# Interleaved position blocks and a wider low-part product in the mixing matmuls of a two-layer FFN kernel

### Which function is being tuned?

```python
h = gelu(embedding @ W0 + b0); h = gelu(h @ W1 + b1)
att = softmax(h @ W2 + b2)                         # (64, 8)
agg_w = einsum('bk,koi->boi', att, weight[..., 0]) # a 64x64 mixing matrix per batch
agg_b = att @ bias_k
out = einsum('boi,bih->boh', agg_w, x) + agg_b[:, :, None]
# L0_ffn: xf = out as rows of 1024
h = layernorm(xf @ gw1.T + gb1); gates = relu(h) @ gw2.T + gb2   # top 2 of 8, with a capacity
main = xf @ weight.T
lora = sum over e of ((xf @ lora_A[e]) * w[:, e]) @ lora_B[e] / 16
x = x + main + lora
# second layer: a grouped convolution over 9 positions, then a feed-forward layer with attention-like
# weights over 8 experts
```

### Which lines change?

The 1024 positions are divided into the 8 blocks in another way. Before, block j held positions 128 j to 128 j + 127; now it holds positions j, j + 8, j + 16, and so on. So the stationary operand of a mixing matmul is now read from `part_h` or `part_l` with a distance of 8 elements (32 bytes) between its columns, and the host lays `w0` out to match; the shape of `w0` in HBM and its DMAs are as before. Besides, the low-part mixing matmul now multiplies by both parts of the mixing matrix (256 columns) instead of the high part alone (128 columns), which adds the product of the two low parts.

```diff
                 pe.wait_ge(mix_ready, t * 2 + 2)
-                xh = part_h[:, 0:D].rearrange("p (j i) -> p j i", j=J)
-                xl = part_l[:, 0:D].rearrange("p (j i) -> p j i", j=J)
+                xh = part_h[:, 0:D].rearrange("p (i j) -> p j i", j=J)
+                xl = part_l[:, 0:D].rearrange("p (i j) -> p j i", j=J)
                 both = mix_hl[:, :, :].rearrange("p s t -> p (s t)")
...
                         pe.matmul(dst, xh[:, j], both, start=True, stop=False, skip_group_check=True)
-                        mm = pe.matmul(dst[:, 0:P], xl[:, j], mix_h, start=False, stop=True, skip_group_check=True)
+                        mm = pe.matmul(dst, xl[:, j], both, start=False, stop=True, skip_group_check=True)
                     mm.then_inc(mixed, 1)
...
     cols0.append(np.zeros((D, 3 * BANK0 - OUT0), cols0[0].dtype))
-    a["w0"] = np.concatenate(cols0, axis=1).reshape(J, P, 3, BANK0).transpose(1, 0, 2, 3)
+    a["w0"] = np.concatenate(cols0, axis=1).reshape(P, J, 3, BANK0)
```

### Where does the old version spend its time?

How to read it: one execution, slowest core, us unless ns; L and a number is a source line. 1 busy time by engine, 2 the same in 40 slices (tenths; PEclk the granted TensorE clock), 3 DMA queues, 4 the chain that set the end, 5 groups by cost and what they waited for, 6 DMA issues and landing times.

```text
span 1399.0 us, 21738 instructions
## 1 busy us (share of the span) xinstructions
PE 1314.3 (94%) x7429; PEld 1205.9 (86%) x7429; DVE 817.7 (58%) x2039; ACT 299.3 (21%) x510; POOL 243.2 (17%) x145
## 2 busy tenths in 40 slices
PE   6699999999999987999999999999999999999998
PEld 6699999999999986878888888888888888888887
DVE  6878888888888885434434434444434544544543
ACT  5422322332232232111111111111111111111111
POOL 4422232222223223200010010010010010010010
PEclk9899999999999999999999999999999999999999
DMA  5423222222322245332332332332332332332330
GB/s 204 154 69 99 70 68 84 86 68 68 102 68 68 88 127 178 101 83 65 98 94 64 98 94 65 90 100 66 96 95 65 89 96 71 85 95 76 88 83 34
DMA packets 100291, 125.68 MB, mean 90 GB/s; under 512 B 5168, under 2 KB 80944, under 8 KB 100272
## 3 DMA queue, kind: packets, MB, share of 16 engines
q1 hardware_dynamic: 100272, 125.43, 31.2%
HBM read 71.62 MB, written 53.80 MB: 90 GB/s over the span
## 4 chain that ended last, share of the span: by engine, by line
PE 49%; DMA 22%; DVE 17%; ACT 5%; issue 4%; DVEq 1%; ACTq 0%; SPq 0%
DMA x_round<-row 13%; PE ps L952 12%; PE ps L954 12%; PE ps L953 12%; DMA z<-x_round 9%; PE ps L1077 5%; PE ps L1078 4%; DVE gate L731 2%; PE ps L995 2%; ACT row L520 2%; DVE row L848 2%; DVE whole L695 2%; DVE part_l L854 2%; ACT part_h L594 1%; DVE whole L698 1%
## 5 line engine op out<-in xcount | busy, mean ns | idle before, releaser
L952 PE MATMUL ps<-weights,lhs_h 128*128 128x396 f32 (+2 forms) x1792 | 633.3, 353 | 14.3 <-DVE row L717 6.3
L953 PE MATMUL ps<-weights,lhs_h 128*128 128x396 f32 (+2 forms) x1792 | 626.0, 349 | 0.0
L954 PE MATMUL ps<-weights,lhs_l 128*128 128x396 f32 (+2 forms) x1792 | 625.6, 349 | 0.0
L952 PEld LDWEIGHTS ps<-weights,lhs_h 128*128 128x128 f32 x1792 | 340.5, 190 | 37.9 <-issue 14.4
L954 PEld LDWEIGHTS ps<-weights,lhs_l 128*128 128x128 f32 x1792 | 339.6, 189 | 21.0
L953 PEld LDWEIGHTS ps<-weights,lhs_h 128*128 128x128 f32 x1792 | 340.0, 190 | 18.5
L483 POOL TENSOR_TENSOR xo<-row,on_all 128x512 f32<-128x512 f32 x64 | 84.0, 1337 | 716.2 <-DVE row L848 716.2
L1077 PE MATMUL ps<-conv_hl,part_h 128*128 128x256 f32 x512 | 127.4, 288 | 42.1 <-DVE part_l L854 42.1
L1077 PEld LDWEIGHTS ps<-conv_hl,part_h 128*128 128x128 f32 x512 | 96.4, 188 | 57.3 <-DVE part_l L854 56.0
L854 DVE TENSOR_TENSOR part_l<-z,part_h 128x516 fp32r<-128x516 f32 x64 | 41.7, 693 | 152.3 <-ACT part_h L594 152.3
L1078 PE MATMUL ps<-conv_hl,part_l 128*128 128x256 f32 x512 | 124.1, 282 | 0.0
(11 more groups left out here) (144 smaller groups left out, 1294.5 us busy)
## 6 DMA issues: line engine op xcount, KB each, us to landing
spill<-row SPq DMA_DIRECT2D x32, 584.5 KB, 3.8
row<-spill SPq DMA_DIRECT2D x31, 584.5 KB, 4.1
z<-x_round SPq DMA_DIRECT2D x32, 516.0 KB, 4.0
xo<-in_x SPq DMA_DIRECT2D x32, 512.0 KB, 4.1
x_round<-row SPq DMA_DIRECT2D x64, 256.0 KB, 5.1
out_x<-xo SPq DMA_DIRECT2D x31, 512.0 KB, 2.9
staging<-in_w SPq DMA_DIRECT2D x8, 832.0 KB, 6.2
bias_in<-cond_rows SPq DMA_DIRECT2D x63, 64.0 KB, 4.1
```

The lines of the kernel that those rows point to most:

```text
L952: pe.matmul(out_ap, lhs[0], rhs[0], start=first, stop=False, skip_group_check=True)
L953: pe.matmul(out_ap, lhs[0], rhs[1], start=False, stop=False, skip_group_check=True)
L954: return pe.matmul(out_ap, lhs[1], rhs[0], start=False, stop=last, skip_group_check=True)
```

### How fast was the old version?

| what | value |
|---|---|
| time, median of 3 runs | 1400.79 us (1396.59 to 1401.72) |
| time of the profiled execution | 1400.79 us |
| its span | 1399.0 us |
| TensorE matmul busy | 1314.3 us (94%), 7429 instructions |
| TensorE weight load busy | 1205.9 us (86%) |
| VectorE busy | 817.7 us (58%) |
| ScalarE busy | 299.3 us (21%) |
| GpSimd busy | 243.2 us (17%) |
| high-part mixing matmuls (L995) | 256, mean 343 ns, busy 64.8 us |
| DMA | 125.68 MB, mean 90 GB/s |

### Faster or slower?

Change in run time: +3.4%.

The changed kernel takes 1444.1 us (median of 4 runs, 1442.56 to 1448.15) against 1398.93 us for the kernel before (median of 4, 1396.59 to 1401.72): a ratio of 1.0335, 95% interval 1.0303 to 1.0366, so 45 us slower.

A forecast was written before the change was run, and what follows sets the result against it. The prediction took TensorE to bound the first phase and added 51 us for strided weight loads to 1400.8 us, with the width hidden behind them: 1452 us, range 1402 to 1482.

The forecast's parts named there:

- the width costs next to nothing: The 256 low-part mixing products go from 128 to 256 columns: 2 to 3 us alone, hidden behind the slower loads.
- the strided weight load doubles, as ScalarE's strided copy does: Weight loads of all 512 mixing products go from 0.11 to 0.21 us, like ScalarE's copy: 51 us more.
- what the mixing costs TensorE, the end pays in full: In the first phase TensorE, busy 228.31 of 230.50 us, is the bound, so added mixing time is paid nearly fully.
- The strongest way to the other side: Mixing loads take strided elements at the old rate; 2 to 3 us remain: 1403 us; about one chance in four.

### Why was the prediction right in its direction and size, and where its steps were off?

**The main cause.** The time went up by 45 us, from 1398.93 to 1444.1, because all 512 mixing matmuls now load a stationary operand whose elements lie 32 bytes apart. Such a load takes 338 ns in place of 188, loads follow each other every 0.24 us, and the matmuls follow the loads: 0.24 us from one to the next, where a pair of them took 0.23. With the stride kept and the low part narrow as before, the kernel took 1446.67 us (ratio 1.0358); with the wider low part and contiguous blocks it took 1396.59 us (ratio 1.0002, 0.9981 to 1.0024). The kernel before took 1396.13 us beside these two.

**Step: the width costs next to nothing.** Right. The prediction gave the wider low part 2 to 3 us by itself and nothing behind slower loads. By itself it lengthened a mixing by 0.11 us and phase A by 1.0 us; behind the strided loads the pair takes 0.48 us with either width, and the period of a tile differs by 0.03 us.

**Step: the strided weight load doubles, as ScalarE's strided copy does.** Right in kind, too small in size. The prediction had the load's pace go from 0.11 to 0.21 us, 0.10 us more a product, taken from ScalarE's 1238 against 632 ns. That reading of ScalarE holds: the same copy, read contiguously, took 616 ns. The load's pace went from 0.114 to 0.240 us, 0.126 more. A mixing of 16 products grew by 1.95 us (1.88 to 3.83 us), and all 32 mixings by 61 us, not 51. The duration in the record grew only by a factor of 1.8 (188 to 338 ns); the pace grew 2.1 times. Two blocks with other distances show what makes it: with 8 bytes between elements the load took 194 ns and the kernel 1397.72 us, with 16 bytes 330 ns and 1438.96 us. So a stride as such costs next to nothing, at 16 bytes nearly the whole cost is there, and going on to 32 bytes adds little. Between 8 and 16 bytes nothing was run. The Trainium skill, "Advanced Engine Details and Errata", section "SBUF Cachelines", says that lines are 16 bytes wide and that at least two hits on a line are needed to hide the access latency. These runs agree: two elements per 16 bytes cost 6 ns a load, one costs 142 ns. That the latency is what the load waits for is not shown by them.

**Step: what the mixing costs TensorE, the end pays in full.** This is the step that failed. The prediction read TensorE, busy for 228.31 of 230.50 us in phase A, as the bound, and charged all 512 products. Two things took 16 of the 61 us away.

- Some 11 us went into a wait that had been there. A loop set the period of the kernel before: the mixing of a tile, VectorE's two sums into `whole`, ScalarE's rounding, its two strided copies into `row` (1.24 us each) and its square root, VectorE's routing, the next mixing matrix, and the next mixing. It took 15.25 us a tile, 0.4 us above TensorE's own work of 14.85 us. Some pieces of the chain of waits of the kernel before, from one turn of that loop (start us, duration us, what ran; of the two copies the chain counts only the part that nothing else on it covers):

```profile
309.06 0.63 ACT lhs_h L511
309.69 1.72 ACT row L520 x2
...
314.13 1.80 DVE gate L731
...
319.94 0.21 DVE mix_hl L682
320.15 0.12 issue
320.27 0.39 PE ps L995
```

  A TensorE that is 99% busy in a stretch was so close to the loop that the busy share didn't tell which of the two was the bound; the chain did, and the prediction didn't read it. When ScalarE's copies in that loop were made contiguous, which leaves TensorE's work as it is, the kernel before got 12 us faster (1382.12 against 1394.07 us) and its period fell to 14.85 us. After the change the roles are reversed: TensorE needs 16.85 us a tile, and the mixing matrix is there before TensorE comes to it. So of the 1.95 us that a mixing grew, 0.35 to 0.4 were free, 28 times. Below, the mixing matrix and the first matmul of a mixing, from the timeline after:

```profile
344.38 0.47 DVE L682 TENSOR_TENSOR mix_hl<-mixs,mix_hl 64x64 fp32r<-64x64 f32 x2
...
345.09 0.40 PE L995 MATMUL ps<-mix_hl,part_h 128*128 128x256 f32 x1
```

  The margin is small, 0.24 us here, because the slower loads lengthen the loop too. From the start of a mixing to the next mixing matrix it took 15.2 us before (304.92 to 320.15) and takes 16.6 us after (328.27 to 344.85). It grew by 1.35 us and not by 1.95, as VectorE begins its sums after the first half of a mixing:

```profile
304.92 0.38 PE L995 MATMUL ps<-mix_hl,part_h 128*128 128x256 f32 x1
306.29 0.69 DVE L695 TENSOR_TENSOR whole<-ps,bias_in 128x512 f32<-128x512 f32 x1 [0.52 <-PE ps L996]
...
328.27 0.34 PE L995 MATMUL ps<-mix_hl,part_h 128*128 128x256 f32 x1
330.56 0.69 DVE L695 TENSOR_TENSOR whole<-ps,bias_in 128x512 f32<-128x512 f32 x1 [1.72 <-PE ps L996]
```

  So even if TensorE had had time to spare, the loop alone would have added about 1.35 of the 1.60 us a tile, an estimate from these rows. And the 0.11 us of the wider low part alone were not free at all, since the loop was the bound and the mixing lies on it.

- Some 5 us never counted: the mixing that starts at 74.84 us before starts at 74.79 us after, though the three mixings ahead of it are 0.6, 2.1 and 2.0 us longer. Two of the three tiles there take 23 us each, in both kernels. Between 28.4 and 74.8 us TensorE is busy for 33.67 us before and 37.45 us after, so the longer mixings fill its waits; the chain of waits in this stretch holds DMAs of the weights (14.7%) and VectorE's splits. From 74.8 us on, 28 tiles add 44.0 us (the last mixing starts at 503.33 us before, at 547.27 after), and the end of phase A, with the last mixing itself, adds 1.7 us: 45.6 us.

With half of the loads strided, the kernel took 1414.84 us against 1394.07, the period rose by 0.62 us and not by half of 1.60, and the end of phase A moved by 16.2 us and not by half of 45.6. That fits a TensorE that first has to use up the same 0.4 us a tile.

The two errors, 10 us too few for the loads and 16 us too many for what the end pays of them, partly cancelled. That the total came so close was in part luck. With the measured 0.126 us a product, the prediction's own sum would have given about 1465 us. The total of 1452 us was 8 us above the 1444.1 measured, and 1.9 us of that come from the kernel before, which the prediction took at 1400.8 us and which has 1398.93 in the comparison.

**The strongest way to the other side.** The prediction gave one chance in four to a load that takes strided elements at the old pace. That happened with 8 bytes between elements (194 ns, 1397.72 us), not with 32.

### What carries over to other kernels?

What a stationary operand that is read with a stride costs in weight-load time depends on the distance between its elements. In float32, every second element was almost as good as contiguous here (194 against 188 ns), and every fourth or eighth doubled the time from one product to the next. Where a layout must be interleaved, try an interleave by two first.

When the load, not the matmul, sets the pace, columns of the moving operand can be added or dropped for next to nothing (128 or 256 columns here, with loads 0.24 us apart); look at the distance between weight loads, not at matmul durations.

Before charging a cost in full to an engine that is 99% busy, read the chain of waits: a loop over other engines may be the bound by a few tenths of a microsecond a turn. Added work on the busy engine is free up to that amount in each turn where it lies off the loop. Where it lies on the loop, as the mixing does here, ask by how much it lengthens the loop too.

### What did the runs show of the hardware that was not expected?

- The step is sharp and almost complete at 16 bytes. Median weight load of 128 x 128 float32 elements: 188 ns contiguous, 194 ns at 8 bytes, 330 ns at 16, 339 ns at 32. Between 8 and 16 bytes nothing was run.
- The record's duration of a weight load understates the change in pace: from contiguous to 32 bytes 1.8 times the duration (188 to 338 ns), 2.1 times the distance between two loads (0.114 to 0.240 us).
